# A graph layer's gathered rows: a ring of 14 quarters in place of two buffers of five

**Profile.** The page is one execution under the profiler, slowest core; times in us unless marked ns, Lnnn a source line. Parts: engine busy times, 40 slices in busy tenths (PEclk is TensorE's granted clock), DMA queues, the critical chain, the costliest instruction groups (busy, mean ns, idle before and its releaser), DMA issues.

```text
span 2519.4 us, 21102 instructions
## 1 busy us (share of the span) xinstructions
PE 1360.6 (54%) x7010; PEld 1149.5 (46%) x7010; DVE 1002.9 (40%) x2202; ACT 916.2 (36%) x1106; POOL 1530.5 (61%) x1628
## 2 busy tenths in 40 slices
PE   4345555555555555555555555555555555555556
PEld 3334444444444444445444444444444444444444
DVE  4234334443333334444333334444333334444345
ACT  3333333333333333333333333333333333333333
POOL 3665656666666656666666656666666666666650
PEclk8566666666666666666666666666666666666667
DMA  7433333333333333333333333333333333333321
GB/s 199 108 83 84 88 86 91 89 88 94 97 89 88 88 86 92 88 88 91 98 91 88 88 86 91 89 88 89 98 91 88 88 87 90 89 88 88 98 65 27
DMA packets 101989, 228.44 MB, mean 91 GB/s; under 512 B 45184, under 2 KB 65460, under 8 KB 91636
## 3 DMA queue, kind: packets, MB, share of 16 engines
q1 hardware_dynamic: 47588, 120.63, 18.5%
q0 software_dynamic: 51584, 105.75, 16.2%
q10 hardware_dynamic: 2704, 0.66, 0.1%
HBM read 218.91 MB, written 8.00 MB: 90 GB/s over the span
## 4 chain that ended last, share of the span: by engine, by line
another core or an unknown queue 55%; DVE 33%; issue 6%; PE 3%; DVEq 1%; DMA 0%; ACT 0%; SPq 0%; ACTq 0%
DVE bank L896 9%; DVE hot L861 7%; DVE prod L883 5%; DVE v L890 4%; DVE lg L885 3%; PE bank L624 1%; DVE gmax L903 1%; DVE ref L867 1%; DVE lgb L940 1%; PE bank L575 1%; DVEq L871 1%; DVE wsum L889 1%; DVE neg_max L914 0%; DVE zp L876 0%
## 5 line engine op out<-in xcount | busy, mean ns | idle before, releaser
L396 POOL DMA_INDIRECT p_rows<-p_tab,src_all x1612 | 1523.4, 945 | 917.7 <-issue 467.0
L613 PE MATMUL bank<-q_win,comb 128*128 128x128 f32 x3224 | 829.0, 387 | 743.7 <-issue 720.1
L613 PEld LDWEIGHTS bank<-q_win,comb 128*128 128x128 f32 x3224 | 672.9, 281 | 848.2 <-issue 844.3
L516 ACT ACTIVATE s<-bank 128x512 f32<-128x512 f32 x403 | 237.6, 590 | 1481.1 <-DVE bank L896 1470.8
L874 DVE SCALAR_TENSOR_TENSOR acc<-acc,fade,bank 65x96 f32 x80 | 24.8, 310 | 1392.4 <-remote 1356.2
L624 PE MATMUL bank<-hot,v 128*65 128x96 f32 x3224 | 419.9, 310 | 211.2 <-DVE v L890 176.2
L624 PEld LDWEIGHTS bank<-hot,v 128*65 128x65 f32 x3224 | 401.3, 188 | 235.6 <-DVE v L890 196.9
L896 DVE TENSOR_TENSOR bank<-bank,p_rows 128x512 f32<-128x512 f32 x403 | 277.0, 687 | 41.4 <-remote 29.3
L484 ACT ACTIVATE comb<-dst_b,row_of 96x1024 f32<-96x1024 int32 (+1 forms) x162 | 217.7, 1344 | 36.3 <-DMA dst_b<-dst_row 36.2
L490 ACT ACTIVATE comb<-comb,ones 96x1024 f32<-96x1024 f32 (+1 forms) x162 | 218.8, 1351 | 2.7
L861 DVE TENSOR_TENSOR hot<-bank,rel 128x960 f32<-128x960 f32 x162 | 184.9, 1142 | 0.0
(11 more groups left out here) (107 smaller groups left out, 312.3 us busy)
## 6 DMA issues: line engine op xcount, KB each, us to landing
dst_b<-dst_row SPq DMA_DIRECT2D x80, 960.0 KB
p_rows<-p_tab,src_all POOLq DMA_INDIRECT x1612
comb<-efT SPq DMA_DIRECT2D x80, 320.0 KB
q_win<-q_tab SPq DMA_DIRECT2D x81, 48.0 KB
p_tab<-s SPq DMA_DIRECT2D x12, 256.0 KB
q_tab<-s SPq DMA_DIRECT2D x12, 256.0 KB
out<-s SPq DMA_DIRECT2D x6, 256.0 KB, 2.3
x_sb<-x SPq DMA_DIRECT2D x2, 512.0 KB, 5.2
```

The lines of the kernel that those rows point to most:

```text
L396: pool.indirect_dma_start(p_rows[:, a, t * H2:(t + 1) * H2], None, p_tab, bass.IndirectOffsetOnAxis(src_all[:, g * TG + t:g * TG + t + 1], ...
L516: nc.scalar.activation(silu_rows(a, q), halves(ps_z[q][:]), ACT.Silu).then_inc(silu_ok, 1)
L613: last = nc.tensor.matmul(ps_z[q][:, (t % TQ) * H2:(t % TQ + 1) * H2], comb[:, a, t * P:(t + 1) * P], q_win[:, a, :], start=True, stop=True)
```

**Starting point.**

| what | value |
|---|---|
| median of 3 runs | 2518.01 us |
| the profiled execution's own time, and its span | 2521.06 us, 2519.4 us |
| TensorE matmul, busy | 1360.6 us (54%) |
| VectorE, busy | 1002.9 us (40%) |
| ScalarE, busy | 916.2 us (36%) |
| GpSimd, busy | 1530.5 us (61%) |
| mean busy share of the 16 DMA engines in most of 40 slices | 0.3 |
| mean granted TensorE clock, share of full speed | 0.645 |

**Reference program.**

```python
h = jnp.maximum(_layernorm(x, axis=-1), 0.0)
# _L0_gnn_ref(h, edge_attr_32, src, dst, weights)
msg_in = jnp.concatenate([h[src], h[dst], edge_attr_32], axis=-1)
messages = swish(msg_in @ W1 + b1) @ W2 + b2
att = softmax(swish(msg_in @ Wa1 + ba1) @ Wa2 + ba2, axis=0)
aggregated = jax.ops.segment_sum(messages * att, dst, num_segments=6250)
upd_in = jnp.concatenate([h, aggregated], axis=-1)
return x + swish(upd_in @ Wu1 + bu1) @ Wu2 + bu2
```

**Patch.** The rows go into a ring of 14 slots of one quarter each. Quarter i, counted through all groups (i = 5g + q), uses slot i % 14, each slot has a semaphore, and GpSimd waits until 14 quarters before i have been added. The second path at the end, for edges that don't fit their windows, is not taken with these data; it only addresses the same memory in another way.

```diff
+    SLOTS = 14
-        p_rows = sb("p_rows", [P, 2, TG * H2])
+        p_rows = sb("p_rows", [P, SLOTS, TQ * H2])
-        gath = [[sem(f"gath{a}{q}") for q in range(NQ)] for a in range(2)]
+        gath = [sem(f"gath{k}") for k in range(SLOTS)]
...
                 for q in range(tiles(g) // TQ):
-                    if not (isinstance(g, int) and g < 2):
-                        pool.wait_ge(z_ok, (g - 2) * NQ + q + 1)
+                    i = g * NQ + q
+                    wait(pool, z_ok, i - SLOTS + 1)
                     for t in range(q * TQ, (q + 1) * TQ):
-                        pool.indirect_dma_start(p_rows[:, a, t * H2:(t + 1) * H2], None, p_tab,
-                                                bass.IndirectOffsetOnAxis(src_all[:, g * TG + t:g * TG + t + 1], 0)).then_inc(gath[a][q], 16)
+                        pool.indirect_dma_start(p_rows[:, i % SLOTS, (t % TQ) * H2:(t % TQ + 1) * H2], None, p_tab,
+                                                bass.IndirectOffsetOnAxis(src_all[:, g * TG + t:g * TG + t + 1], 0)).then_inc(gath[i % SLOTS], 16)
...
             def add_rows(g, a, q):
                 dve.wait_ge(z_done, g * NQ + q + 1)
-                dve.wait_ge(gath[a][q], per(a, g, 16 * TQ))
-                nc.vector.tensor_tensor(ps_z[q][:], ps_z[q][:], p_rows[:, a, q * 512:(q + 1) * 512], ALU.add).then_inc(z_ok, 1)
+                i = g * NQ + q
+                dve.wait_ge(gath[i % SLOTS], 16 * TQ * (i // SLOTS + 1))
+                nc.vector.tensor_tensor(ps_z[q][:], ps_z[q][:], p_rows[:, i % SLOTS, :], ALU.add).then_inc(z_ok, 1)
```

More of the change, by code:

```diff
@@ L414, in gather_all @@
                     for t in range(tiles(g)):
-                        pool.indirect_dma_start(p_rows[:, 0, t * H2:(t + 1) * H2], None, p_tab,
+                        pool.indirect_dma_start(flat(p_rows)[:, t * H2:(t + 1) * H2], None, p_tab,
                                                 bass.IndirectOffsetOnAxis(src_i[:, t:t + 1], 0)).then_inc(g_gath, 16)
-                        pool.indirect_dma_start(p_rows[:, 1, t * H2:(t + 1) * H2], None, q_tab,
+                        pool.indirect_dma_start(flat(p_rows)[:, (TG + t) * H2:(TG + t + 1) * H2], None, q_tab,
                                                 bass.IndirectOffsetOnAxis(dst_g[:, t:t + 1], 0)).then_inc(g_gath, 16)
@@ L1025, in group_any @@
                         dve.wait_ge(g_z, g * NQ + q + 1)
-                        link(nc.vector.tensor_tensor(ps_z[q % 2][:], ps_z[q % 2][:], p_rows[:, 0, q * 512:(q + 1) * 512], ALU.add))
-                        nc.vector.tensor_tensor(ps_z[q % 2][:], ps_z[q % 2][:], p_rows[:, 1, q * 512:(q + 1) * 512], ALU.add).then_inc(g_zok, 1)
+                        link(nc.vector.tensor_tensor(ps_z[q % 2][:], ps_z[q % 2][:], flat(p_rows)[:, q * 512:(q + 1) * 512], ALU.add))
+                        nc.vector.tensor_tensor(ps_z[q % 2][:], ps_z[q % 2][:], flat(p_rows)[:, (NQ + q) * 512:(NQ + q + 1) * 512], ALU.add).then_inc(g_zok, 1)
                         logits(0, q, g_th, g * NQ + q + 1, g_silu, (g * NQ + q) * 2)
```

**After the run.** Change in run time: +0.48%.

The kernel with the ring takes 2532.91 us (median of 10 runs, 2530.19 to 2537.43) against 2522.62 us for the kernel before, run beside it. The ratio is 1.0048, with a 95% interval of 1.0037 to 1.0058: slower by about 12 us by the ratio, 10.3 us between the medians. The forecast was 2526 us.

A forecast was written before the change was run, and what follows sets the result against it. The prediction took GpSimd's gather bursts to hold back TensorE's work or signals, and so VectorE's additions. The start's 20 us less the end's 11 gave +9 us, taken a little lower: 2526 us, between 2508 and 2538.

The forecast's parts named there:

- The stall ends when the burst has ended, and is not a wait for rows.: Steady groups: VectorE's 17.9 us stall, of 29.9 us, ends after GpSimd's burst of gathers; ten quarters are already there.
- The steady cycle stays.: Steady groups: each addition still releases one quarter, five per group, so bursts stay 20 gathers and the stall stays.
- The first burst gets 20 us longer, and the first group with it.: Start: 16 more gathers of 0.94 + 0.30 us lengthen GpSimd's first burst about 20 us, delaying the first group's additions equally.
- an overlap: Start: part of the first burst's stretch may overlap, so a little less than the summed +9 us was taken.
- The end gives back 11 us.: Last bursts: eight gathers move out and 20 become 12, saving 9.9 us plus about 1 us of the 3.1 us stall.
- The other side, 2507 us,: Start: first group's wait hangs on something other than the burst's end, leaving only the end's gain; over 0.3% faster: 0.17.

**Why the prediction was right.**

**The main cause.** The longer lead (14 quarters ahead in place of ten) puts 16 more gathers into GpSimd's first burst, and while a burst lasts, TensorE's work and the additions that wait for it come through late. Before VectorE's first addition to the accumulator GpSimd had made 100 gathers in place of 84, and that addition came 23.4 us later (187.81 in place of 164.37). At the end the lead gives only 12.5 us back. The rest, 11.7 us with a drift of 0.8, is the measured slowdown (ratio 1.0048, 1.0037 to 1.0058). With the lead alone taken back to ten quarters, in the same ring, the ratio was 0.9998; with the four quarters gained in the middle of the run it was 1.0042, and there one stall grew from 17.9 to 40.1 us.

**"The stall ends when the burst has ended, and is not a wait for rows."** Right for the long stalls, and the whole forecast rests on it. With a burst of 36 gathers in the middle of the run the stall became 40.1 us. With half of the gathers left out, the steady group fell from 29.9 to 16.0 us, and with the rows loaded by SyncE to 14.0 us. But one of the lines that it was read from agreed by luck: the stall of 3.1 us behind the last burst, of eight gathers, ended with the sums themselves. Their matmuls in the kernel before ended at 2446.37 + 6.28 = 2452.65, and VectorE went on at 2452.81:

```profile
2446.37 6.28 PE L624 MATMUL bank<-hot,v 128*65 128x96 f32 x40 [2.16 <-DVE v L890]
```

So that group shows that a short burst leaves no long stall, and not how long after a burst a stall ends. That lag is no constant: from the last gather's end to VectorE's next instruction it is 2.6 us after 12 gathers, 3.7 after 20, 6.0 after 36 and 8.2 after 64.

The matmuls show who is held. These are the costliest matmuls of the changed kernel and of the one whose rows SyncE loads (busy, mean ns, then the idle time just before them):

```profile
L614 PE MATMUL bank<-q_win,comb 128*128 128x128 f32 x3224 | 829.9, 387 | 767.4 <-issue 763.5 <-ACT s L517 0.4
```

```profile
L626 PE MATMUL bank<-q_win,comb 128*128 128x128 f32 x3224 | 412.5, 281 | 19.6 <-ACT s L529 15.0 <-DMA q_win<-q_tab 4.6
```

The same 3224 instructions have 763.5 us of "issue" before them in one kernel, a wait for nothing that the profile shows, and none listed in the other. In the changed kernel's trace such instructions follow each other at 0.7 us or more during a stall. The first line below is the sums that the addition in the last line waits for:

```profile
2410.84 5.17 PE L625 MATMUL bank<-hot,v 128*65 128x96 f32 x40 [2.16 <-DVE v L891]
...
2417.11 0.37 PE L614 MATMUL bank<-q_win,comb 128*128 128x128 f32 x1 [0.46 <-issue]
...
2417.81 0.37 PE L614 MATMUL bank<-q_win,comb 128*128 128x128 f32 x1 [0.33 <-issue]
...
2418.50 0.38 PE L614 MATMUL bank<-q_win,comb 128*128 128x128 f32 x2 [0.32 <-issue]
...
2432.03 0.31 DVE L875 SCALAR_TENSOR_TENSOR acc<-acc,fade,bank 65x96 f32 x1 [17.90 <-remote]
```

By this trace, in which the ends of matmuls are modelled, the sums had ended at 2416.01, and VectorE went on 16 us later. So it is either the signal of finished work that comes late, or an end that the trace shows too early. The clock does not make these steps: the granted clock was 1.00 (2.4 GHz) from 2417 to 2420 us, where the steps above stand, and fell to 0.50 (1.2 GHz) from 2424 to 2432.

What inside the chip ties TensorE to the gathers stays open; no run here separates it. The Trainium skill, "SBUF — State Buffer", section "Who interferes with whom", which is about the ports of SBUF, says that DMA does not contend with a compute engine and that TensorE waits for no one. The trace agrees for rows that SyncE loads (groups of 14.0 us); beside GpSimd's gathers TensorE was held (groups of 29.9 us), so as a rule for the whole machine the second half does not hold here. Whether a port of SBUF has a part in it, no run here shows.

**"The steady cycle stays."** Right: groups of 29.9 us in both traces, a drift of 0.8 us over the steady stretch. Each addition still releases one quarter, so a longer ring shifts which quarter is gathered, not when.

**"The first burst gets 20 us longer, and the first group with it."** Right in size: the burst lasted 19.0 us longer and began 2.3 us later, and the first addition to the accumulator came 23.4 us later. The picture of additions that wait for the burst's end was too simple: two came through inside it, at 97.35 and 118.99. The forecast took about 1 us off for an overlap that did not show: without the later begin of the burst 21.1 us are left, a little more than the 20 of the 16 gathers. A gain as large does not follow from a shorter burst: with a lead of six quarters GpSimd stopped at 90.58, but VectorE went on at 100.45, held by ScalarE, which waited for a load and then filled an array; the ratio was 1.0007 where 0.996 to 0.998 was expected.

**"The end gives back 11 us."** Right: 12.5, of which 11.1 in the group whose 20 gathers became 12 and 0.8 in the one that lost its eight. The gathers that are missing there are as many as those added at the start, but a group without gathers still takes 14 us, and one with eight took only 15.1, so part of them saves nothing. This floor makes the exchange a loss.

**The time.** The forecast of 2526 us was 2518 and 8 us more. It lies 6.9 us under the measured 2532.91, and 4.6 of these are the base: run beside the changed kernel, the kernel before took 2522.62 us.

**The other side, 2507 us,** needed a first group that hangs on something else than the burst. It does not at ten quarters and more; at six it does.

**What to carry to other kernels.**

Before deepening a buffer, ask whether anyone waits for what is in it: here VectorE stood 17.9 us in each group, and rows were not what it stood for. A deeper lead moves work of the producer to the front; if the producer's activity itself holds another engine, that costs at the start what it can only partly give back at the end. A last burst that is shorter than the others is a free experiment in the trace: here eight gathers in place of 20 took the stall from 17.9 to 3.1 us and pointed to what it hung on. Ask also what ended the short stall, though: here it was the sums' own matmuls, and the lag read from it meant nothing.

**What was not expected of the hardware.**

GpSimd's indirect gathers hold TensorE though TensorE does not read the rows that they fetch: halving the gathers took the kernel from 2533 to 1422 us, and loading as many bytes by SyncE, in neighbouring rows, to 1257 us (on a chip where the kernel before took 2554), while each gather is only 0.94 us of GpSimd's time. The profile books the loss as "remote" on VectorE and as "issue" on TensorE, so no wait names GpSimd.

The Trainium skill, "Perfetto Trace Analysis", section "DMA Instruction — SWDGE (GPSIMD)", says that such an instruction's recorded end is the end of descriptor making, and not of the data's movement. The trace agrees, but the movement fills little of the lag of 2.6 to 8.2 us between the last gather's end and the release. After the first burst of the changed kernel, whose last gather ended at 126.15, no packet moved on any DMA queue from 128 us until VectorE went on at 134.39:

```profile
DMA packets 0, 0.00 MB, mean 0 GB/s; under 512 B 0, under 2 KB 0, under 8 KB 0
```

In that stretch TensorE was still slow, with 1.7 us of "issue" before a matmul of 0.37 us:

```profile
130.89 0.37 PE L614 MATMUL bank<-q_win,comb 128*128 128x128 f32 x1 [1.74 <-issue]
```

So the arrival of the rows is not what holds TensorE at that point. What does, no run here shows.
